# A stencil and adapter kernel: row ghosts by matmuls, the expert table made among the grid loads, and a reordered first half batch

### Which function is being tuned?

```python
def _L0_cond_ref(f, A_grid, B_grid, dt):
    Af = A_grid[None] * f[:, None]
    Bf = B_grid[None] * f[:, None]
    gradv_Af = _grad(Af[:, 0], 1) + _grad(Af[:, 1], 2)
    gradvv_Bf = _grad2(Bf[:, 0], 1) + _grad2(Bf[:, 1], 2) + _grad(_grad(Bf[:, 2], 2), 1) + _grad(_grad(Bf[:, 2], 1), 2)
    df = -gradv_Af + gradvv_Bf * 0.5
    return jnp.maximum(f + df * dt[:, None, None], 0.0)
...
    # _grad: central difference, one-sided rows (-3, 4, -1) / 2 at the two ends
    # _grad2: second difference, one-sided rows (2, -5, 4, -1) at the two ends
...
def _L1_cond_ref(hidden_states, domain_id, ...):
    hidden = gelu(einsum('bsd,ad->bsa', hidden_states, down_W) + down_b)
    expert_out = einsum('bsa,boa->bso', hidden, expert_W[idx]) + expert_b[idx][:, None, :]
    domain_output = where(valid, expert_out, hidden)
    hidden = einsum('bsa,da->bsd', domain_output + domain_emb[idx][:, None, :], up_W) + up_b
    x = hidden + hidden_states
    return (x - mu) * rsqrt(var + LN_EPS) * ln_gamma + ln_beta
```

### What does the change do?

The weights of the borders are put in small selection matrices (sels), and TensorE multiplies them with eight grid rows; VectorE multiplies the results in PSUM with the border rows of x, at the start, ahead of the grids. dt of all batches is loaded once and u now carries dt/2, so the grids are no longer halved: plain additions and subtractions on VectorE make them, a half of the columns at a time for the y direction and the centre. A memset and a mask replace two small DMAs that zero the ends. The down, up, vector and expert weights are loaded from ScalarE's queue; the table rows are staged in six groups in tiles that are free in the prologue and stored in six DMAs, interleaved on ScalarE with the first u, z and W. The first half batch has its own order on each engine (first_products, first_terms, first_stencil), and its D is added to U on VectorE instead of by a DMA. The loop over the other batches keeps its order; it loses the load of dt for each batch. In the diff below most waits of the first_ functions are left out.

```diff
+        stages = [staged[:, :, :], row3(xbT[:, :, :].rearrange("p c s -> p (c s)")), row3(xT[:, :, :].rearrange("p c s -> p (c s)")),
+                  row3(u[:, 1, :, :].rearrange("p t d -> p (t d)")), row3(firstG.rearrange("p n j d -> p (n j d)")), comb[:, :, :]]
+        stage_rows = [range(0, 4), range(4, 7), range(7, 10), range(10, 13), range(13, 16), range(16, 18)]
...
-            sp.wait_ge(s["sum_ready"], 1)
-            sp.dma_start(expert, expert_W.rearrange("e p a -> p e a")).then_inc(s["expert_in"], 16)
...
+                    sp.dma_start(rf[p0:p0 + NB, :, :], x[:, r0:r0 + 2, :]).then_inc(s["border_in"], 16)
...
+            for q in range(4):
+                sp.dma_start(dt2[NB * q:NB * q + NB, :], dt_b.rearrange("(b a) -> b a", a=1)).then_inc(s["border_in"], 16)
+            sp.dma_start(c_c[:, :, :], grid_v[1][0]).then_inc(grid_in["B0"], 16)
+            sp.dma_start(c_xm[:, :, :], grid_v[0][0]).then_inc(grid_in["A0"], 16)
+            sp.dma_start(f[:, 0, :, :], x_v[0]).then_inc(f_in[0], 16)
+            sp.dma_start(c_z[:, :, :], grid_v[1][2]).then_inc(grid_in["B2"], 16)
+            sp.dma_start(B1s, grid_v[1][1]).then_inc(grid_in["B1"], 16)
+            sp.dma_start(c_ym[:, :, :], grid_v[0][1]).then_inc(grid_in["A1"], 16)
             sp.dma_start(f[:, 1, :, :], x_v[1]).then_inc(f_in[1], 16)
+            def comb_store(n):
+                rows_n = stage_rows[n]
+                sp.wait_ge(s["staged_ready"], n + 1)
+                sp.wait_ge(s["comb_sb_ready"], rows_n[-1] + 1)
+                sp.dma_start(comb_dram[rows_n[0]:rows_n[-1] + 1].rearrange("e p d -> p e d"), stages[n]).then_inc(comb_stored[n], 16)
...
+            def first_products():
+                pool.tensor_tensor(out=Z[:, :, H:H + 1], in0=u[:, 0, :, H:H + 1], in1=c_z[:, :, H:H + 1], op=ALU.mult).then_inc(s["zcol_done"], 1)
+                pool.tensor_tensor(out=c_dedge[:, :, :, :], in0=ends_of(c_z[:, :, :]), in1=w_edge[:, 2, :, :, :], op=ALU.mult).then_inc(s["edge_ready"], 1)
+                pool.tensor_tensor(out=D[:, 0, :, 1:H], in0=Z[:, :, 2:H + 1], in1=Z[:, :, 0:H - 1], op=ALU.subtract).then_inc(s["d_done"], 1)
+                pool.tensor_tensor(out=C[:, 0, :, :], in0=f[:, 0, :, 0:H], in1=W[:, :, :], op=ALU.mult).then_inc(s["c_done"], 1)
+                pool.tensor_tensor(out=Yp[:, 0, :, 0:H], in0=u[:, 0, :, 1:H + 1], in1=c_yp[:, :, 1:H + 1], op=ALU.mult).then_inc(s["y_done"], 1)
...
+            for n, grid in enumerate((A_grid[0], B_grid[0], B_grid[2])):
+                for side in range(2):
+                    r0 = (0, S - 4)[side]
+                    act.dma_start(grid_rows[4 * side:4 * side + 4, n, :], grid[r0:r0 + 4, :]).then_inc(s["rows_in"], 16)
...
+            act.dma_start(expert, expert_W.rearrange("e p a -> p e a")).then_inc(s["expert_in"], 16)
...
+            def comb_rows(n):
+                rows_n = stage_rows[n]
+                first = rows_n[0]
+                if n == 2:
+                    act.wait_ge(s["ghosts_ready"], 1)
+                if n == 4:
+                    act.wait_ge(s["comb_ps_ready"], E)
+                act.activation(stages[n][:, :, DD:DD + CB], biasT[:, :, first:rows_n[-1] + 1].rearrange("p c e -> p e c"),
+                               ACT.Copy).then_inc(s["staged_ready"], 1)
+                for e in rows_n:
+                    if e < E:
+                        act.wait_ge(s["comb_ps_ready"], e + 1)
+                    act.activation(stages[n][:, e - first, 0:DD], y_ps[e % R][:, :] if e < E else upT[:, :], ACT.Copy).then_inc(s["comb_sb_ready"], 1)
...
+            act.wait_ge(s["bias_ready"], CB)
+            for n in range(2):
+                comb_rows(n)
+            scale_half(0, 0, 0)
             scale_by_dt(0, 0)
+            comb_rows(2)
             act.wait_ge(grid_in["B2"], 16)
+            for J in (slice(0, H + 1), slice(H + 1, DD)):
+                act.activation(c_z[:, :, J], c_z[:, :, J], ACT.Copy, scale=0.5).then_inc(s["z_ready"], 1)
+            comb_rows(3)
+            act.wait_ge(s["seeded"], 5)
             centre_weights(0, 0, 0)
+            comb_rows(4)
             scale_half(0, 0, 1)
             centre_weights(0, 0, 1)
+            comb_rows(5)
...
+            pe.wait_ge(s["sel_ready"], 1)
+            for r in range(2):
+                bank = u_ps[:, :, :].rearrange("p t h -> p (t h)")[:, r * DD:r * DD + DD]
+                pe.matmul(bank, sels[:, r, :], grid_rows[:, 0, :], start=True, stop=False)
+                last = pe.matmul(bank, sels[:, 2 + r, :], grid_rows[:, 1, :], start=False, stop=True)
+            last.then_inc(s["co_ps"], 1)
...
+            for e in range(E):
+                if e == 2:
+                    pe.wait_ge(s["cz_read"], 1)
+                if e >= R:
+                    pe.wait_ge(s["comb_sb_ready"], e + 1 - R)
+                pe.matmul(y_ps[e % R][:, :], expert[:, e, :], upT[:, :], start=True, stop=True).then_inc(s["comb_ps_ready"], 1)
...
+                pe.wait_ge(s["uv_done"], 1)
+                        add(c, V[:, 0, t, :], (t + 1) % T, shift_down if t == T - 1 else ident, start=(t == 0))
+                pe.wait_ge(s["u_sum"], 1)
+                        add(c, U[:, 0, t, :], (t - 1) % T, shift_up if t == 0 else ident)
+                    pick = picks[:, 0:NB + 1:NB]
+                    pe.matmul(x_ps[c][:, 0:S:S - 1], ghosts[:, c * P:c * P + P], pick, start=False, stop=False, skip_group_check=True)
+                pe.wait_ge(s["c_done"], 1)
+                        add(c, C[:, 0, t, :], t)
+                pe.wait_ge(s["ym_done"], 1)
+                pe.wait_ge(s["ghost_done"], 1)
+                        add(c, Ym[:, 0, t, :], t)
+                pe.wait_ge(s["y_done"], 1)
...
+                dve.wait_ge(s["border_in"], 10 * 16)
+                dve.tensor_tensor(out=ra0, in0=rf, in1=u_ps[:, :, :].rearrange("p t h -> p (t h)").rearrange("p (r d) -> p r d", r=2),
+                                  op=ALU.mult).then_inc(s["co_read"], 1)
...
+            row_ghosts()
+            halves = (slice(0, H), slice(H, DD))
+            yp_halves = (slice(0, H + 1), slice(H + 1, DD))
+            def centre_grid(h):
+                J = halves[h]
+                dve.tensor_tensor(out=c_c[:, :, J], in0=c_c[:, :, J], in1=B1s[:, :, J], op=ALU.add).then_inc(s["coef_ready"], 1)
+            def column_grids(h):
+                J = yp_halves[h]
+                dve.tensor_tensor(out=c_yp[:, :, J], in0=B1s[:, :, J], in1=c_ym[:, :, J], op=ALU.subtract).then_inc(s["coef_ready"], 1)
+                J = halves[h]
+                if h == 0:
+                    dve.wait_ge(s["yghost_ready"], 2)
+                dve.wait_ge(s["coef_ready"], 6 + 3 * h)
+                dve.tensor_tensor(out=c_ym[:, :, J], in0=c_ym[:, :, J], in1=B1s[:, :, J], op=ALU.add).then_inc(s["coef_ready"], 1)
...
+            dve.wait_ge(grid_in["B0"], 16)
+            dve.wait_ge(grid_in["A0"], 16)
+            dve.tensor_tensor(out=c_xp[:, :, :], in0=c_c[:, :, :], in1=c_xm[:, :, :], op=ALU.subtract).then_inc(s["coef_ready"], 1)
+            dve.memset(c_xp[0:1, 0, :], 0.0).then_inc(s["coef_ready"], 1)
+            dve.tensor_tensor(out=c_xm[:, :, :], in0=c_c[:, :, :], in1=c_xm[:, :, :], op=ALU.add).then_inc(s["coef_ready"], 1)
+            dve.tensor_scalar(c_xm[:, T - 1, :], c_xm[:, T - 1, :], mask[:, :], None, ALU.mult).then_inc(s["coef_ready"], 1)
...
+            def first_terms():
+                dve.tensor_tensor(out=U[:, 0, :, :], in0=u_ps[:, :, :], in1=c_xp[:, :, 0:H], op=ALU.mult).then_inc(s["xp_done"], 1)
+                dve.tensor_tensor(out=V[:, 0, :, :], in0=u_ps[:, :, :], in1=c_xm[:, :, 0:H], op=ALU.mult).then_inc(s["xm_done"], 1)
+                dve.tensor_tensor(out=Z[:, :, 0:H], in0=u_ps[:, :, :], in1=c_z[:, :, 0:H], op=ALU.mult).then_inc(s["z_done"], 1)
+                dve.tensor_tensor(out=de_part[:, 0, :, :], in0=u_ps[:, :, 0:4], in1=c_dedge[:, 0, :, :], op=ALU.mult).then_inc(s["de_ready"], 1)
+                dve.tensor_reduce(D[:, 0, :, 0:1], de_part[:, 0, :, :], AX.X, ALU.add).then_inc(s["edge_done"], 1)
+                dve.wait_ge(grid_in["B1"], 16)
+                centre_grid(0)
+                dve.tensor_tensor(out=yg_part[:, :, :, :], in0=ends_of(B1s), in1=w_edge[:, 0, :, :, :], op=ALU.mult).then_inc(s["yghost_ready"], 1)
+                dve.tensor_tensor(out=V[:, 0, :, :], in0=V[:, 0, :, :], in1=D[:, 0, :, :], op=ALU.subtract).then_inc(s["uv_done"], 1)
+                dve.tensor_tensor(out=U[:, 0, :, :], in0=U[:, 0, :, :], in1=D[:, 0, :, :], op=ALU.add).then_inc(s["u_sum"], 1)
+                dve.wait_ge(grid_in["A1"], 16)
+                dve.tensor_tensor(out=c_yghost[:, :, :, :], in0=ends_of(c_ym[:, :, :]), in1=w_edge[:, 1, :, :, :], op=ALU.mult).then_inc(s["yghost_ready"], 1)
+                column_grids(0)
+                dve.tensor_tensor(out=c_yghost[:, :, :, :], in0=c_yghost[:, :, :, :], in1=yg_part[:, :, :, :], op=ALU.add).then_inc(s["yghost_ready"], 1)
```

(134 more changed lines are left out.)

237 lines of the change are left out of this document (106 added, 131 removed).

### What does the profiler show before the change?

The page is one execution under the profiler, slowest core; times in us unless marked ns, Lnnn a source line. Parts: engine busy times, 40 slices in busy tenths (PEclk is TensorE's granted clock), DMA queues, the critical chain, the costliest instruction groups (busy, mean ns, idle before and its releaser), DMA issues.

```text
span 652.9 us, 12912 instructions
## 1 busy us (share of the span) xinstructions
PE 604.8 (93%) x3889; PEld 461.7 (71%) x3889; DVE 596.9 (91%) x920; ACT 550.0 (84%) x1005; POOL 557.6 (85%) x460
## 2 busy tenths in 40 slices
PE   2058899999999999999999999999999999999994
PEld 2025777787777777778877777777878777877782
DVE  4938789999999999999999999999999999999975
ACT  4437688989989888898998888889899888888974
POOL 1524789999999999999999999999999999999951
PEclk9988899999999999999999999999999999999998
DMA  8897656667776666666777666666667776666452
GB/s 307 259 254 250 162 141 158 191 190 206 209 204 165 191 186 177 175 183 189 201 209 209 171 183 189 182 176 174 191 197 209 209 180 175 193 186 178 101 179 96
DMA packets 38369, 123.84 MB, mean 190 GB/s; under 512 B 8745, under 2 KB 9296, under 8 KB 33616
## 3 DMA queue, kind: packets, MB, share of 16 engines
q1 hardware_dynamic: 28848, 89.55, 37.7%
q0 software_dynamic: 9216, 33.56, 29.6%
q10 hardware_dynamic: 288, 0.52, 0.3%
HBM read 51.74 MB, written 38.31 MB: 138 GB/s over the span
## 4 chain that ended last, share of the span: by engine, by line
PE 88%; DMA 4%; SPq 3%; POOL 2%; ACT 1%; DVE 1%; issue 0%; DVEq 0%; POOLq 0%; ACTq 0%
PE x_ps L545 43%; PE y_ps L582 17%; PE x_ps L592 16%; PE y_ps L584 8%; PE x_ps L560 2%; PE y_ps L517 1%; DMA c_yp<-in_L_cond_B_grid_dram 1%; DMA U<-D 1%; DMA comb_dram<-staged 1%; SPq L197 1%; SPq L194 1%; POOL c_c L279 1%; POOL C L323 0%; POOL Yp L330 0%; DVE g L804 0%
## 5 line engine op out<-in xcount | busy, mean ns | idle before, releaser
L323 POOL TENSOR_TENSOR C<-f,W 128x1024 f32<-128x1024 f32 x64 | 162.1, 2533 | 5.1 <-ACT W L392 0.8
L330 POOL TENSOR_TENSOR Yp<-u,c_yp 128x1024 f32<-128x1024 f32 x64 | 151.9, 2374 | 0.0
L582 PE MATMUL y_ps<-comb,hT 128*128 128x512 f32 x256 | 131.0, 593 | 0.8 <-ACT hT L481 0.8
L592 PE MATMUL x_ps<-xT,downT 128*128 128x512 f32 x256 | 115.2, 593 | 0.7 <-ACT xT L460 0.7
L584 PEld LDWEIGHTS y_ps<-wide,xbT 128*128 128x128 f32 x512 | 64.1, 140 | 67.5 <-issue 67.5
L384 ACT ACTIVATE u_ps<-f,dts 128x1024 f32<-128x1024 f32 x64 | 71.3, 1115 | 35.7 <-DVE V L766 35.6
L790 DVE SCALAR_TENSOR_TENSOR y_ps<-y_ps,neg_mean,gamma 128x512 f32<-128x512 f32 x128 | 90.2, 751 | 4.5 <-ACT spent L440 4.5
L739 DVE TENSOR_TENSOR Z<-u_ps,c_z 128x1024 f32<-128x1024 f32 x64 | 78.1, 1220 | 15.5 <-ACT u_ps L384 15.3
L804 DVE SCALAR_TENSOR_TENSOR g<-y_ps,rstd,beta 128x512 f32<-128x512 f32 x128 | 89.7, 742 | 1.1 <-POOL rstd L337 0.7
L440 ACT ACTIVATE spent<-y_ps,neg_mean 128x512 f32<-128x512 f32 x128 | 86.9, 692 | 0.0
L766 DVE TENSOR_TENSOR V<-u_ps,D 128x1024 f32<-128x1024 f32 x64 | 78.4, 1225 | 8.9 <-DVE u_ps L762 0.5
(11 more groups left out here) (101 smaller groups left out, 1220.8 us busy)
## 6 DMA issues: line engine op xcount, KB each, us to landing
f<-in_x_dram SPq DMA_DIRECT2D x32, 1024.0 KB, 4.8
U<-D POOLq DMA_DIRECT2D x64, 512.0 KB, 5.1
out_dram<-g SPq DMA_DIRECT2D x64, 512.0 KB, 2.7
comb<-comb_dram SPq DMA_DIRECT2D x32, 258.0 KB, 4.3
comb_dram<-staged SPq DMA_DIRECT2D x18, 258.0 KB, 2.6
c_xp<-in_L_cond_B_grid_dram SPq DMA_DIRECT2D x1, 1024.0 KB, 4.8
c_xm<-in_L_cond_A_grid_dram SPq DMA_DIRECT2D x1, 1024.0 KB, 6.9
c_yp<-in_L_cond_B_grid_dram SPq DMA_DIRECT2D x1, 1024.0 KB, 8.9
```

Of the source, the lines that this page charges most:

```text
L323: pool.tensor_tensor(out=C[:, h, :, :], in0=f[:, k, :, J], in1=W[:, :, :], op=ALU.mult).then_inc(s["c_done"], 1)
L330: pool.tensor_tensor(out=Yp[:, h, :, 0:n], in0=u[:, k, :, lo:lo + n], in1=c_yp[:, :, lo:lo + n], op=ALU.mult).then_inc(s["y_done"], 1)
L582: pe.matmul(y_ps[t][:, :], hT[:, t * P:t * P + P], comb[:, k, 0:DD], start=True, stop=False, skip_group_check=True)
L592: last = pe.matmul(x_ps[(CB + k) % 2][:, :], downT[:, c, :], xT[:, c, :], start=(c == 0), stop=(c == CB - 1))
```

### What were the times without the change?

| what | value |
|---|---|
| median of 3 runs | 654.55 us (653.1 to 657.34) |
| profiled execution, its own time | 654.75 us |
| its span | 652.9 us |
| TensorE matmuls busy | 604.8 us (93%) |
| VectorE busy | 596.9 us (91%) |
| ScalarE busy | 550.0 us (84%) |
| GpSimd busy | 557.6 us (85%) |

### What happened to the run time?

The edit cost 0.53% of the run time.

The changed kernel takes 657.79 us (median of 17 runs, 657.45 to 659.12), against 654.48 us before in the same runs. The ratio is 1.0053, with a 95% interval of 1.0043 to 1.0063: it is slower by half a per cent, and 636 us had been forecast. The profiled execution spans 656.4 us, 3.5 us more than before.

A forecast was written before the change was run, and what follows sets the result against it. The prediction took the prologue's chain through expert table and first half batch as the bound: next anchor at 60.5 instead of 79.05 us, 18.5 us saved, 654.5 - 18.5 = 636 us, range 629 to 645.

The forecast's parts named there:

- A time within 1% of the old one: Whole kernel: the outcome of a time within 1% of the old, chance 0.05; faster by over 1% had 0.93.
- the loop stays: Steady loop from 79.05 us on: TensorE's chain is hardly touched, so 573.9 of the 652.9 us stay.
- the first step: Old prologue: table until 59.1 us, first half batch until 63.7, next batch's first half waiting until 79.05 us.
- when the first half batch is complete: Prologue up to the first half batch's end: 42 to 43 us instead of 63.7, with compute limiting.
- all loads be in: Start of the prologue: about 8.5 MB land by 20 to 25 us at 419 to 441 GB/s.
- The row ghosts: VectorE in the prologue: about 9 us of row ghosts, from 11 us on.
- strongest counter case: ScalarE's prologue: u and W held behind late table rows, about 662 us; slower by over 1% had chance 0.02.
- Grid passes: VectorE before the first half batch is complete: some nine passes of 1.22 us each.
- the overlap: From the first half batch's end to the next anchor: 15.3 us become about 18, adding 2.4 us of grids.

### Why was the prediction wrong?

**The main cause.** The changed kernel is slower, 657.79 instead of 654.48 us, because VectorE finishes its share of the first batch later than before: its last product of the second half batch starts at 65.49 instead of 61.72 us (3.8 us later), and the batches behind it follow at a fixed distance. In the changed kernel and in six variants of it the span ends 579.1 to 579.2 us after TensorE ends that half batch. Up to the end of this product VectorE was idle for 20.5 us before and 19.4 us after; its busy time rose from 42.5 to 47.35 us. Of the busy time, 4.3 us before and 6.4 us after are the excess of operations that met a GpSimd operation. So the 3.8 us are 2.8 us more work, 2.1 us more of this blocking and 1.1 us less idle time: the early ghosts and loads hardly shortened VectorE's waiting, and the grid passes and the additions of D were added to its work. A time within 1% of the old one had been given a chance of 0.05.

When only the order on ScalarE was changed, so that VectorE didn't wait for u and for the z grid, that product came 5.15 us earlier and the time fell by 5.0 us, to 652.8 us. With the two row grids also made ahead of the row ghosts it came 11.1 us earlier than in the changed kernel and the time was 646.3 us.

**Right: the loop stays and the loss or gain lies in the prologue.** The prediction kept some 574 us for the batches. The distance from the end of the second half batch to the end of the span was 579.95 us before and 579.1 us after. Of the 0.85 us the removed wait for the added D is 0.28 us; the rest wasn't isolated.

**Incomplete at the first step: what bounded the kernel before.** The prediction followed one chain: expert table until 59.1 us, first half batch until 63.7 us, products of the next batch until 79.05 us. The table did gate the first half batch, but the second half stood behind another chain of nearly the same length. VectorE waited 10.7 us for border loads, made the row ghosts from 45.1 to 56.7 us and the second half's last product from 61.7 to 62.95 us. ScalarE began the u that this product releases at 63.49 us, 0.5 us after it. So beside the table there was a path half a microsecond shorter, and taking the table away alone could not have given the 18.5 us. That is argued from the trace; the table wasn't moved alone. The change moves both, so this alone doesn't explain the miss; the sizes and the overlap below do.

**Wrong in size: when the first half batch is complete.** The prediction let all loads be in by 20 to 25 us, gave VectorE 9 us of row ghosts, 5 us of row grids and nine passes of 1.22 us, and had the half batch complete at 42 to 43 us. It was 59.8 us. Three terms were missing or too small, all on VectorE:
- The row ghosts were put at 11 to 20 us. They ran from 17.2 to 28.1 us, behind matmuls of the border rows that end at 22.3 us, and so ended 8 us later than forecast. The row grids, whose inputs had landed by 15.9 us, waited behind them. Leaving the ghosts out on top of ScalarE's new order gave 7.2 us; merely letting the row grids go first gave 6.5 us (4.4 us at the first product, the rest from other meetings with GpSimd). In the kernel before, the ghosts cost nothing because the table took longer: they ended at 56.7 us and the table's matmuls at 59.1 us, although the second half's u had lain in PSUM since 39.7 us.
- ScalarE makes u and the z grid behind table rows that start only when the expert weights land at 26.2 us, and that load, which runs beside the grids, took 19.0 us in place of 10.2 us. The loads moved 13 to 332 GB/s in their first 11 us and 374 to 419 GB/s only after that, and ended near 30 us. That the grids lengthen the load wasn't tested alone. VectorE waited 3.0 and 2.0 us. Undoing that order gave 5.0 us. The prediction named this as its strongest counter case, at 662 us and a small chance; the wait was there, and smaller than VectorE's own work.
- Grid passes were put at 1.22 us. Those that meet a GpSimd operation took 2.64 and 3.40 us, and a small one of 32 columns 2.34 us: 5.8 us in excess. In the old kernel the operations of the batches had one input in PSUM and took 1.22 us while GpSimd ran. The new ones, grid additions and the products to which D is added, have both inputs in SBUF.

8 + 5.0 + 5.8 is 18.8 us, against 17.3 us of error (59.8 less 42.5); the surplus was slack in the estimate, whose VectorE terms add up to 36 us only.

**Wrong in the overlap: from there to the next batch.** The prediction took the old 15.3 us from the end of the first half to the U terms of the next batch and added 2.4 us for two grid passes: 18 us. It took 23.2 us (59.8 to 83.0 us). The old 15.3 us held none of VectorE's products for the second half: the last of them ended at 62.95 us, 0.8 us before the first half did at 63.7 us. In the changed kernel it ended at 66.7 us, 6.9 us after the first half. That is why the first half is complete 3.9 us earlier than before and the kernel is slower all the same.

TensorE stood idle for 9.9 us between the halves, where it had stood 2.5 us before. Its granted clock was 0.50 from 56 to 60 us already, after an earlier wait of 4.5 us for VectorE; it was 0.50 at the restart, and the second half took 7.58 us. With ten useless matmuls in the gap it had its full clock, took 4.94 us, and the kernel 655.87 us. The low clock is a consequence: the gaps exist because VectorE is late. It was there in part before too (0.66 from 66.4 to 70.5 us), where the same half took 6.57 us. So the 3.5 us between the spans are a start 3.3 us later and a half batch 1.0 us longer, less the 0.85 us saved behind it.

**The wait between VectorE and GpSimd is shown, not only argued.** When GpSimd's C was held back until the grids were made, the kernel became faster by 1.9 us although GpSimd did the same work up to 5.7 us later: c_ym fell from 3.40 to 1.23 us. When instead all grid passes went first, they took 1.22 us each and the two additions of D rose from 1.21 to 3.35 and 3.38 us, each ending 1.1 us, its own time, after a GpSimd operation ended. The Trainium skill states this in "SBUF — State Buffer", section "SBUF: two separate sides": the port pair that VectorE and GpSimd share is an exclusive lock held for a whole instruction, and a VectorE operation with two SBUF inputs takes it against a GpSimd operation that reads SBUF. The traces agree with it, in all the operations named.

The trace of the kernel before has what looks like such a wait already. A VectorE operation of 128x4 elements took 4.46 us, where the median of the eight of its kind is 0.17 us, and it ended at 21.2 us, as did the GpSimd operation beside it (start us, us, engine and line):

```profile
16.74 4.46 DVE L661 TENSOR_SCALAR c_yghost<-c_yp 128x4 f32<-128x4 f32 x1
```

```profile
15.93 5.24 POOL L279 TENSOR_TENSOR c_c<-g 128x2048 f32<-128x2048 f32 x1 [13.59 <-ACT g L367]
```

This one has a single input, in SBUF, so two inputs in SBUF may not be the only case that waits; no run tested it.

### What carries over to other kernels?

Before forecasting that a prologue gets shorter, list for each engine when its last product ahead of the steady part is ready; the chain of waits shows only the path that won, and here another stood half a microsecond behind it. Work moved into a prologue's early, loaded time costs what it delays: put what needs data that is already in first (the two row grids), and what nobody waits for yet (ghosts, table rows) after it, on each engine's own order. Where VectorE must make sums with both inputs in SBUF, place them where GpSimd is idle, or keep one input in PSUM. And before a gap is carried over from the old trace as it stands, look at what the engines did in it and ahead of it.

### What did the runs show of the hardware that was not expected?

- An operation of 128x32 elements on VectorE took 2.34 us, and 0.2 us or less when GpSimd had been held back. The blocking goes both ways: with the grids first, GpSimd's Yp took 3.35 us instead of 2.35 us.
- The expert weights, 1 MB, took 19.0 us from issue to landing among the grid loads, where the same load took 10.2 us before.
- Early matmuls went at half pace while the clock column still showed 1.00: in the table of the changed kernel the weight loads of the 128x512 matmuls start at these times (start us, us, idle before):

```profile
29.90 0.34 PEld L570 LDWEIGHTS y_ps<-upT,g 128*128 128x128 f32 x1 [0.52 <-issue]
...
30.75 0.23 PEld L570 LDWEIGHTS y_ps<-upT,g 128*128 128x128 f32 x1 [0.52 <-issue]
...
31.23 0.19 PEld L570 LDWEIGHTS y_ps<-upT,g 128*128 128x128 f32 x1 [0.24 <-issue]
...
31.66 0.19 PEld L570 LDWEIGHTS y_ps<-upT,g 128*128 128x128 f32 x1 [0.24 <-issue]
```

The distance falls from 0.85 to 0.43 us near 31 us. The border matmuls, ahead of that, stood 0.85 us apart as well, and VectorE waited 3.1, 2.1 and 0.6 us for them; no run had them at the shorter distance. In this stretch the spacing tells more than the clock column.
